# Attention stage of a two-layer graph network: row maxima taken over the target term alone, 16-bit pieces instead of f32 products, loop written out

### What does this kernel compute?

```
Wh = (h @ W_w + W_b).reshape(N, 2, 128)
s, t = einsum('nhd,d->nh', Wh, a_src), einsum('nhd,d->nh', Wh, a_dst)
e = leaky_relu(s[src] + t[dst], 0.2)
m = segment_max(e, src);  ex = exp(e - m[src])
alpha = ex / segment_sum(ex, src)[src]
x = x + segment_sum(alpha[:, :, None] * Wh[dst], src)
```

### What was edited?

The maximum is taken over t alone, and s and leaky_relu, which both keep the order, are put on afterwards, for each node. For this, t is also stored in the table's row as three 16-bit pieces for each head (one store of all pieces, from the stage before). VectorE packs the pieces of a group, TensorE transposes them in one product, VectorE spreads them over a row for each head, and 16-bit products write "t, or -BIG for other nodes" straight to PSUM. The masked f32 matrices and their transposes are gone. s and m are cut into pieces by bit masks and brought to the slots by one 16-bit product for each of the four columns, in place of two f32 ones; the pieces are then summed. "other" has another layout (node, then column). The gathers read their indices without a copy, and the loop over 256 groups is written out on every engine.

```diff
-TW = 260
 HW = HD + 1
 TCOL = 2 * HW
+PW = TCOL + HEADS
+TW = PW + 3
+TPC = HEADS * PIECES
+TROWS = SUB * TPC
...
+                    sp.wait_ge(parted, 1)
+                    with nc.allow_non_contiguous_dma(reason="the pieces of two numbers of a row"):
+                        sp.dma_start(wh_table.rearrange("(t p) c -> p t c", p=P)[:, :, PW:TW], t_part[:, :, :]).then_inc(t_out, 16)
+                    sp.wait_ge(t_out, 16)
...
+                    t_of = t_part[:, :, :].bitcast(BF16).rearrange("p t (h i) -> p t h i", i=PIECES)
+                    chain(v.tensor_copy(left[:, :, :], TS[:, :, 0:HEADS]))
+                    for i in range(PIECES):
+                        chain(v.tensor_copy(t_of[:, :, :, i], left[:, :, :]))
+                        if i + 1 < PIECES:
+                            chain(v.tensor_tensor(left[:, :, :], left[:, :, :], t_of[:, :, :, i], ALU.subtract))
...
+                        v.memset(bit_mask[:, i, :], -2 ** (8 * i))
+                    v.tensor_copy(iota4[:, :, :], iota[:, :, None].to_broadcast([P, P, SUB]))
+                    v.tensor_copy(eps[:, :], eps[:, :]).then_inc(parted, 1)
+                    v.tensor_scalar(lowered[:, :, :], ident[:, None, :].to_broadcast([P, HEADS, P]), -BIG, None, ALU.mult)
...
-        idx_ring = [sb(f"idx_ring{i}", [P, SUB], I32) for i in range(RING)]
...
+                    for k in range(GROUPS):
+                        if k >= RING:
+                            g.wait_ge(agg_ps, k - RING + 1)
                         for c in range(SUB):
-                            g.indirect_dma_start(G[sl][:, c, :], None, wh_table,
-                                                 bass.IndirectOffsetOnAxis(ap=idx_ring[sl][:, c:c + 1], axis=0)).then_inc(got[sl], 16)
-                    repeat(g, GROUPS, RING, [(0, gather)])
+                            g.indirect_dma_start(G[k % RING][:, c, :], None, wh_table,
+                                                 bass.IndirectOffsetOnAxis(ap=slot_idx[0][:, k, c:c + 1], axis=0)).then_inc(got[k % RING], 16)
...
-                    repeat(act, GROUPS, RING, [(0, index), (3, members), (7, fades), (7, weigh)])
+                    steps_of([(5, falls), (2, members), (5, fades), (6, weigh)])
...
+                    def turn_t(k):
+                        pe.wait_ge(t_packed, k + 1)
+                        if k >= 1:
+                            pe.wait_ge(t_spread, k)
+                        pe.transpose(t_turn, t_flat[k % 2], identb[:, :]).then_inc(t_turned, 1)
+
+                    def turn_other(k):
+                        pe.wait_ge(other_ready, k + 1)
+                        if k >= 1:
+                            pe.wait_ge(member_ready, k)
                         for c in range(SUB):
-                            last = pe.transpose(pM[:, c, :], other[k.slot(RING)][:, c, :], identb[:, :])
+                            last = pe.transpose(pM[:, c, :], other[k % RING][:, :, c], identb[:, :])
                         last.then_inc(otherT, 1)
...
+                    def bound(k):
+                        pe.wait_ge(t_spread, k + 1)
+                        if k >= 2:
+                            pe.wait_ge(reduced, k - 1)
...
+                            pe.matmul(pX[k % 2][:, c, :, :], other[k % RING][:, :, c], lowered[:, :, :], start=True, stop=False)
+                            last = pe.matmul(pX[k % 2][:, c, :, :], spread_to[:, c, :], t_row[k % 2][0:TROWS, :, :], start=False, stop=True)
+                        last.then_inc(bounded, 1)
+
+                    def expand(k):
+                        pe.wait_ge(member_ready, k + 1)
+                        pe.wait_ge(cut_ready, k + 1)
+                        pe.wait_ge(t_spread, min(k + 3, GROUPS))
+                        if k >= 1:
+                            pe.wait_ge(summed_at, k)
+                        for c in range(SUB):
+                            last = pe.matmul(pE[:, NARROW * c:NARROW * (c + 1)], member[k % MRING][:, c, :],
+                                             cut[k % 4][:, PIECES - 1:, :].rearrange("p i q -> p (i q)").bitcast(BF16).rearrange("p (x b) -> p x b", b=2)[:, :, 1],
+                                             start=True, stop=True)
+                        last.then_inc(expanded, 1)
...
-                    repeat(pe, GROUPS, RING, [(5, transpose_masked), (2, transpose_other), (3, expand_s), (7, aggregate), (5, expand_m)])
+                    steps_of([(5, expand), (2, turn_t), (1, turn_other), (7, aggregate), (2, bound)])
...
+                        v.tensor_tensor(other[k % RING], iota4[:, :, :], slot_locb[0][:, k, None, :].to_broadcast(full), ALU.not_equal).then_inc(other_ready, 1)
...
+                    def spread_t(k):
+                        v.wait_ge(t_turned, k + 1)
+                        if k >= 2:
+                            v.wait_ge(bounded, k - 1)
+                        two = [TROWS, HEADS, P]
+                        v.tensor_tensor(t_row[k % 2][0:TROWS, :, :], t_turn[:, None, :].to_broadcast(two),
+                                        of_head[:, :, None].to_broadcast(two), ALU.mult).then_inc(t_spread, 1)
+
+                    def reduce(k):
+                        v.wait_ge(bounded, k + 1)
+                        if k >= 2:
+                            v.wait_ge(top_zs, k - 1)
+                        v.tensor_reduce(tile_max[k % 2][:, :], pX[k % 2][:, :, :, :].rearrange("p c h e -> p h c e"), AX.XY, ALU.max).then_inc(reduced, 1)
...
+                        v.tensor_tensor(top_z[k % 2][:, :], SM[:, t, 0:HEADS].rearrange("p t c -> p (t c)"), tile_max[k % 2][:, :], ALU.add).then_inc(top_zs, 1)
...
+                        v.scalar_tensor_tensor(top_e[k % 2][:, :], top_z[k % 2][:, :], SLOPE, top_z[k % 2][:, :], ALU.mult, ALU.max).then_inc(top_es, 1)
...
+                        three = [P, PIECES, 2 * HEADS]
+                        v.tensor_tensor(cut[k % 4][:, 0:PIECES, :].bitcast(I32), SM[:, t, :].bitcast(I32).to_broadcast(three),
+                                        bit_mask[:, :, :].to_broadcast(three), ALU.bitwise_and).then_inc(cut_done, 1)
...
+                        v.tensor_tensor(cut[k % 4][:, PIECES:, :], cut[k % 4][:, 0:PIECES - 1, :], cut[k % 4][:, 1:PIECES, :], ALU.subtract).then_inc(cut_ready, 1)
...
+                        v.tensor_reduce(at_slot[k % 2], pE[:, 0:SUB * NARROW].rearrange("p (c i q) -> p c q i", i=PIECES, q=2 * HEADS),
+                                        AX.X, ALU.add).then_inc(summed_at, 1)
...
-                    def mask(k):
-                        v.wait_ge(e_ready, k.v + 1)
-                        if k.past(2):
-                            v.wait_ge(maskedT, k.v - 1)
-                        for h in range(HEADS):
-                            v.scalar_tensor_tensor(masked[k.slot(2)][:, h, :, :], other[k.slot(RING)], -BIG,
-                                                   e_rec[k.slot(MRING)][:, :, h:h + 1].to_broadcast([P, SUB, P]),
-                                                   ALU.mult, ALU.add).then_inc(masks_ready, 1)
...
-                            v.tensor_reduce(tile_max[k.slot(2)][:, h:h + 1], pX[h][:, :, :].rearrange("p c e -> p (c e)"),
-                                            AX.X, ALU.max).then_inc(reduced, 1)
...
-                    repeat(v, GROUPS, RING, [(2, others), (8, add), (6, exponent), (4, score), (5, reduce), (4, leaky), (5, running), (4, mask), (5, drops)])
+                        v.wait_ge(e_ready, k + 1)
+                        if k >= 2:
+                            v.wait_ge(weight_ready, k - 1)
+                        v.tensor_tensor(expo[k % 2][:, :, :], e_rec[k % 2][:, :, :], at_slot[k % 2][:, :, HEADS:2 * HEADS], ALU.subtract).then_inc(expo_ready, 1)
+
+                    def add(h):
+                        def one(k):
+                            if h == 0:
+                                if k % SUB == 0:
+                                    add_tile[:] = group_tiles(k)
+                                v.wait_ge(agg_ps, k + 1)
+                                v.wait_ge(fade_ready, k + 1)
+                                if k >= 1:
+                                    v.wait_ge(acc_done, k)
+                            a = acc[:, bass.ds(add_tile[k % SUB], 1), h * HW:(h + 1) * HW].rearrange("p t c -> p (t c)")
+                            done = v.scalar_tensor_tensor(a, a, fade[k % 4][:, h:h + 1], pA[k % 2][:, h * HW:(h + 1) * HW], ALU.mult, ALU.add)
+                            if h + 1 == HEADS:
+                                done.then_inc(acc_done, 1)
+                        return one
+                    steps_of([(4, top_score), (2, pack_t), (6, sum_pieces), (4, top_leaky), (6, score), (4, running), (6, leaky), (4, cut_bits), (6, exponent),
+                              (2, spread_t), (4, cut_rest), (8, add(0)), (8, add(1)), (1, others), (3, reduce)])
```

(156 more changed lines are left out.)

118 lines of the change are left out of this document (40 added, 78 removed).

### What did one profiled run look like?

The page is one execution under the profiler, slowest core; times in us unless marked ns, Lnnn a source line. Parts: engine busy times, 40 slices in busy tenths (PEclk is TensorE's granted clock), DMA queues, the critical chain, the costliest instruction groups (busy, mean ns, idle before and its releaser), DMA issues. The chain is left out here.

```text
span 4212.5 us, 83069 instructions
## 1 busy us (share of the span) xinstructions
PE 3372.6 (80%) x19886; PEld 2614.7 (62%) x19887; DVE 2763.4 (66%) x6925; ACT 1766.7 (42%) x5369; POOL 2498.7 (59%) x2953
## 2 busy tenths in 40 slices
PE   0199995799999999999928999999766666666664
PEld 0067774699999999999923444444355554544453
DVE  9989885878777877777775434343355555555553
ACT  0011110456555655555511222222166666666663
POOL 0057675677777777777702333333277777777774
PEclk9999999999998999989868999999977878888886
DMA  3112122344444444443642323232233333333336
GB/s 116 27 22 20 20 20 44 86 100 102 101 101 102 101 101 101 101 101 101 87 106 91 139 119 139 119 139 119 120 102 103 103 104 103 104 104 103 103 103 126
DMA packets 175653, 400.68 MB, mean 95 GB/s; under 512 B 76126, under 2 KB 106037, under 8 KB 169302
## 3 DMA queue, kind: packets, MB, share of 16 engines
q0 software_dynamic: 126336, 254.22, 25.7%
q1 hardware_dynamic: 49238, 145.51, 9.0%
HBM read 277.27 MB, written 122.20 MB: 95 GB/s over the span
## 5 line engine op out<-in xcount | busy, mean ns | idle before, releaser
L918 POOL DMA_INDIRECT arena<-wh_table,idx_ring x1024 | 1036.2, 1012 | 360.9 <-issue 295.5
L1348 POOL DMA_INDIRECT arena<-rel_table,slot_idx x880 | 847.8, 963 | 279.7 <-issue 173.9
L1404 PE MATMUL rA<-arena 128*128 128x256 f32 x1760 | 618.5, 513 | 337.4 <-DMA arena<-rel_table,slot_idx 182.2
L1404 PEld LDWEIGHTS rA<-arena 128*128 128x128 f32 x1760 | 431.9, 257 | 437.6 <-ACT arena L1371 178.1
L1452 DVE TENSOR_TENSOR X<-X,rA 128x256 f32 x880 | 369.3, 420 | 492.8 <-PE rA L1404 490.8
L1298 PE MATMUL qH<-arena,hT 128*128 128x512 f32 x1568 | 687.7, 596 | 0.0
L1156 POOL TENSOR_TENSOR inv_deg<-inv_deg,arena 128x16 f32 x880 | 260.3, 296 | 648.1 <-POOL inv_deg L1156 428.9
L936 ACT ACTIVATE arena<-arena,expo 128x128 f32<-128x128 bf16 x2048 | 623.1, 390 | 5.8 <-DVE expo L1063 5.8
L996 PE MATMUL pA<-arena 128*128 128x129 f32 x4096 | 576.8, 299 | 0.9 <-ACT arena L936 0.9
L366 POOL DMA_INDIRECT records<-arena x156 | 352.2, 2258 | 349.6 <-ACT arena L407 305.0
L996 PEld LDWEIGHTS pA<-arena 128*128 128x128 f32 x4096 | 532.6, 210 | 1.1 <-ACT arena L936 1.1
(11 more groups left out here) (231 smaller groups left out, 4926.4 us busy)
## 6 DMA issues: line engine op xcount, KB each, us to landing
rel_table<-arena SPq DMA_DIRECT2D x49, 2048.0 KB, 6.2
arena<-wh_table,idx_ring POOLq DMA_INDIRECT x1024
arena<-rel_table,slot_idx POOLq DMA_INDIRECT x880
wh_table<-proj SPq DMA_DIRECT2D x49, 130.0 KB, 2.3
arena<-wh_table SPq DMA_DIRECT2D x49, 130.0 KB, 2.1
X<-in_x SPq DMA_DIRECT2D x1, 6144.0 KB
out<-X SPq DMA_DIRECT2D x1, 6144.0 KB
arena<-in_L_gnn_W_r SPq DMA_DIRECT2D x2, 2048.0 KB
```

The source lines that it names most:

```text
L918: g.indirect_dma_start(G[sl][:, c, :], None, wh_table, bass.IndirectOffsetOnAxis(ap=idx_ring[sl][:, c:c + 1], axis=0)).then_inc(got[sl], 16)
L1348: g.indirect_dma_start(G1[k % RING][:, c, :], None, rel_table, bass.IndirectOffsetOnAxis(ap=slot_idx[1][:, k, c:c + 1], axis=0)).then_inc( ...
L1404: pe.matmul(qA[c][:, 0:DIM], W1[sl][:, c, :], G1[k.slot(RING)][:, c, :], start=True, stop=True).then_inc(agg1, 1)
```

### How fast was the old version?

| what | us |
|---|---|
| kernel before, median of 3 runs (4212.16 to 4217.31) | 4215.75 |
| the profiled execution, its own time | 4214.19 |
| span of that execution in the trace | 4212.5 |
| TensorE matmuls busy, share of the span | 3372.6 (80%) |
| VectorE busy | 2763.4 (66%) |
| GpSimd busy | 2498.7 (59%) |
| ScalarE busy | 1766.7 (42%) |
| start of the first gather of the attention stage, from the span's start | 753.46 |

### What was predicted before the run?

It took GpSimd's gathers as today's bound and the TensorE-VectorE circle as the new one: 5.4 us a group, 40 us more in 256 groups, plus 10 us for piece store and set-up, giving 4265 us, range 4145 to 4400 (8 in 10).

### Faster or slower?

The edit cost 14.0% of the run time.

The changed kernel takes 4808.72 us (median of 4 runs, 4804.73 to 4811.7), against 4216.53 us for the kernel before (4 runs, 4212.16 to 4223.96): a ratio of 1.1402, with a 95% interval of 1.1382 to 1.1422. It is slower by 592 us.

A forecast was written before the change was run, and what follows sets the result against it.

The forecast's parts named there:

- the circle of waits: Attention stage: TensorE and VectorE wait for each other within a step, cannot overlap; 5.4 us a group, 0.15 over today.
- the circle's own length: One turn per group in the attention stage: TensorE, VectorE and two hand-overs, 5.3 to 5.6 us, taken as 5.4.
- the sums: TensorE's share of the turn in the attention stage: taken at 2.03 us a group.
- the bounds: TensorE's added 16-bit products in the attention stage: about 1.0 us a group.
- side case: Attention stage: a lower TensorE clock in the circle's pauses would push the time to 4400 us; no chance of its own.
- the whole TensorE part without the bounds: TensorE's other work in the turn, 0.39 + 2.03 + 0.3 + 0.25 us, less 0.3 of overlap between groups.
- VectorE's part: VectorE's work in the turn: spread 0.4, 0.15, additions 0.60, comparison 0.35 to 0.69 us.
- The comparison in the new layout: VectorE's comparison in the attention stage: the new layout halves the old 685 ns or leaves it, 0.35 to 0.69 us.
- The gain on GpSimd: Attention-stage gathers: without long ones, 5.0 us a group in place of 5.25, giving back 63 us.
- that other side: Attention stage: the circle closes under 5.0 us, GpSimd's undisturbed gathers set the pace, about 4162 us; faster given 0.37.
- The reason given for the long gathers: Attention stage: about one gather a group is long, as the 1.44 us one beside VectorE's two masking operations.
- The set-up: Before the attention stage: piece store and set-up mostly hide behind the loading of records; 10 us added.

### Why the prediction missed

The forecast was 4265 us, with 8 chances in 10 for 4145 to 4400; the kernel took 4808.72. The direction was right, and the circle of waits named for it is there. But the circle's own length makes 121 us of a loss of 598 in the stage; the larger part came by the clock, which the sum left out.

**The main cause.** In the new order of a step, VectorE's spread of t waits for TensorE's transpose of t, VectorE's comparison (which makes "other") comes after the spread and both additions, TensorE's transposes of "other" wait for the comparison, and the sums (the f32 products with the gathered rows), the bounds (the 16-bit products that write "t, or -BIG") and the next transpose of t stand behind them. The two engines can't overlap in this circle, so TensorE rests about 1.5 us in each of 256 groups (293.3 us before 196 of them in the trace). After the rest the granted clock is at 0.5 (1.2 GHz) for most of the sums, and these take 3.3 us in the mean of 226 groups, instead of 1.84 at the full clock. These 1.5 us are most of the 1.86 by which a group (7.60 us) is longer than one at the full clock (5.74). With the comparison made one step ahead and nothing else changed, the kernel took 4181.7 us, with the clock at 0.91: the circle and what follows from it are worth 627 us. With the circle kept and the rest filled with eight useless products, it took 4325.5 us at a clock of 1.00: that shows 121 us as the price of the circle itself in the stage and 477 us as that of the lower clock.

The Trainium skill describes the effect, in "TensorE: Matmul & The Clock Gate", section "HAM oscillation — how this bites in real kernels": a kernel whose TensorE waits between bursts starts each burst at the lower level. This trace agrees in mechanism: in the group looked at, 0.50 in the windows after the rest and 1.00 for the bounds, with a mean of 0.66 from 1000 to 1500 us. The waits in the page's example last about 3 to 5 us; here rests of about 1.5 us were enough, and the measurement decides.

**The step that failed** is the one sentence on the clock. The prediction named the pauses as a reason for a lower clock, but held it for a side case that ends at 4400 us, and its sum took the sums at 2.03 us, the duration in a kernel where TensorE rests seldom (busy for 97% of the stage) and has a mean clock of 0.92. Here the duration read from that stage did not carry over to one in which TensorE rests in every group. The sums alone were mis-sized by 1.3 us a group (3.34 measured), and the upper end of 4400 us for a lower clock had no sum behind it.

**The circle's own length** was forecast as 5.3 to 5.6 us a group, 5.4 in the sum. With the rest filled it measured 5.69 us from turn to turn, 5.74 in the mean, so the price of the circle itself was 121 us and not 40. The term that was too small is that of the bounds: 1.0 us forecast, without a row behind it, and 1.75 measured, though the granted clock was 1.00. In the run with the rest filled, the eight added products, as many and as wide as the bounds, took 1.05 us. So the number of columns does not explain the 1.75; what does stays open. The other terms were a little long: the whole TensorE part without the bounds was forecast as 2.65 us after the overlap and measured as 2.5, and VectorE's part was forecast as 1.5 to 1.85 us, with 0.15 for two hand-overs, and measured as 1.4 with the hand-over to TensorE (spread 0.41, additions 0.6, comparison 0.41, a little overlapped).

**The comparison in the new layout** was left open between 350 and 685 ns; it takes 410 ns. The Trainium skill, in "VectorE: DVE Perf Modes", section "What auto-detection actually checks", says that the doubled rate asks for tensors that are all 16-bit with a step of one. This trace agrees: the old form repeated one value along the innermost axis and took 685 ns for 512 elements, the new one does not.

**The gain on GpSimd was real, and unused.** The forecast said that the gathers get shorter once the two masking operations are gone. They went from a mean of 1.012 us to 0.957 us, but GpSimd no longer set the pace: it waited 729 us for the sums. Only with the circle cut does the gain arrive: 1312.6 us of gathers, 34 us less than before, against 63 us forecast for undisturbed gathers. The 1024 gathers themselves got 53 us shorter there (0.960 us in the mean); 19 us of that went into longer waits for the sums (27.8 us instead of 8.5). For that other side, 4162 us were forecast, 54 less than the kernel before, and 4181.7 us were measured, 46 less than the kernel before beside it.

**The reason given for the long gathers was wrong.** The forecast put them down to VectorE's two masking operations, because a gather of 1.44 us (from 1502.30 to 1503.74) ran beside them. The trace before points to the short instruction behind the masks, which caps the drop of the maximum at 0 (L1057):

```profile
1503.44 0.29 DVE L1057 TENSOR_SCALAR drop<-above 128x2 f32<-128x2 f32 x1
...
1563.27 1.35 DVE L1033 SCALAR_TENSOR_TENSOR arena<-arena,e_rec 128x512 f32<-128x512 bf16 x2
1563.30 0.94 POOL L918 DMA_INDIRECT arena<-wh_table,idx_ring  x1 [0.30 <-issue]
...
1564.55 0.20 DVE L1057 TENSOR_SCALAR drop<-above 128x2 f32<-128x2 f32 x1
```

The long gather ends with L1057 (1503.73). The one from 1563.30 runs beside the masks all along, is over before L1057 starts, and takes 0.94 us. So it is in the whole stage: of 226 gathers over 1.02 us, 224 met L1057, and the 99 gathers that ran beside the masks for over 0.5 us without meeting it took 0.95 us in the mean. The change moved this operation to ScalarE, which is why its effect went too. No run moved it alone.

**The set-up** was forecast at 10 us; the first gather moved by 1.5 us. The store of the pieces was issued at 711.95 us and landed 19.2 us later, while VectorE waited for the records until 726.57 and worked on them until 753.6, so it was hidden.

### What carries over to other kernels?

When each engine runs its parts of a software pipeline in a fixed order, write down for each pair of engines who waits for whom in the same step. If the waits go both ways with long work between, the two engines take turns, and their times add up instead of overlapping; making one producer a step earlier cut the circle here, without an instruction more, and was worth 627 us. And a TensorE that begins to rest in each group can't be costed with durations from a stage where it was nearly always busy: its granted clock may change too, and here that was four fifths of the loss (477 of 598 us). Last, an instruction that runs beside a slow one need not be what slows it: look at those that ran beside it without harm, and at what ends when it ends.

### What did the hardware show that was not expected?

A rest of about 1.5 us in a group of 7.6 us was enough to hold the mean granted clock at 0.66, with TensorE busy for 81% of the time (402.90 of 500 us). With the circle cut it was busy for 91% (453.66 of 500 us) and had 0.91; with the rest filled by eight products, also 91% (455.22 us) and 1.00. So the busy share alone does not order these runs.

Products of 256 columns with 16-bit operands did not all cost the same at a granted clock of 1.00. The unread ones followed each other every 0.11 us (8 in 1.05 us, the last one's 0.27 us included), those of the bounds every 0.22 us (8 in 1.75 us). The bounds differ in several ways at once: a stationary operand read with a stride, every second one with 24 rows only, and two products added in PSUM. No run here separates these, so the cause stays open.

In the first 45 us of the stage the clock column and the durations do not fit together. The granted clock reads 1.00 from 780 to 800 us, yet a group of sums that starts at 791.87 us takes 3.75 us, as long as those at 0.50 later. The trace holds no clock record ahead of 804.2 us, and the column shows 1.00 where there is none: a 1.00 ahead of the first record is no measurement, and is better checked against durations.
